# A recurrent cell's closing half-steps: three products of split parts become one f32 product on a whole state

**Profile.** The page is one execution under the profiler, slowest core; times in us unless marked ns, Lnnn a source line. Parts: engine busy times, 40 slices in busy tenths (PEclk is TensorE's granted clock), DMA queues, the critical chain, the costliest instruction groups (busy, mean ns, idle before and its releaser), DMA issues.

```text
span 2160.9 us, 37573 instructions
## 1 busy us (share of the span) xinstructions
PE 2093.5 (97%) x10632; PEld 1734.9 (80%) x10632; DVE 1782.5 (82%) x5276; ACT 1249.4 (58%) x2084; POOL 1074.4 (50%) x865
## 2 busy tenths in 40 slices
PE   7888799999999999999999999999999999999998
PEld 6877799987777777777777777777777777777778
DVE  7999899998777778777778777777877777787787
ACT  1000111115777777777777777777777777777776
POOL 0000033334666666666666666666666666666664
PEclk9999999999999999999999999999999999999999
DMA  9999999997342333234233323423332342333320
GB/s 409 430 430 431 427 414 429 428 430 283 129 162 97 121 138 129 97 127 164 97 121 136 131 97 127 165 97 121 137 130 97 124 167 97 121 132 136 108 87 12
DMA packets 76703, 416.67 MB, mean 193 GB/s; under 512 B 4088, under 2 KB 4216, under 8 KB 55304
## 3 DMA queue, kind: packets, MB, share of 16 engines
q1 hardware_dynamic: 76680, 416.40, 49.7%
HBM read 415.04 MB, written 1.34 MB: 193 GB/s over the span
## 4 chain that ended last, share of the span: by engine, by line
PE 84%; DMA 9%; DVE 5%; issue 1%; ACT 1%; POOL 0%; SPq 0%; DVEq 0%
DMA pair_buf<-in_pair 9%; PE xg_ps L450 5%; PE xg_ps L452 4%; PE xg_ps L451 4%; PE u_ps L450 4%; PE r_ps L451 4%; PE u_ps L452 4%; PE r_ps L452 4%; PE r_ps L450 4%; PE u_ps L451 4%; PE r_ps L456 4%; PE u_ps L456 4%; PE hg_ps L460 4%; PE hg_ps L456 4%; PE r_ps L460 4%; PE u_ps L460 4%
## 5 line engine op out<-in xcount | busy, mean ns | idle before, releaser
L319 POOL TENSOR_TENSOR x_lo<-pair_buf,x_hi 128x512 fp32r<-128x512 f32 (+1 forms) x394 | 501.0, 1271 | 626.4 <-ACT x_hi L663 626.4
L347 POOL TENSOR_TENSOR ua<-u,att_bc 128x512 f32<-128x512 f32 (+1 forms) x399 | 506.8, 1270 | 31.8 <-ACT u L654 31.8
L645 ACT ACTIVATE xg_ps<-xg_ps,w_nat 128x512 f32<-128x512 f32 (+1 forms) x399 | 259.9, 651 | 366.8 <-PE xg_ps L452 366.7
L819 DVE SCALAR_TENSOR_TENSOR keep<-ua,h_ps 128x512 f32<-128x512 f32 (+1 forms) x398 | 268.3, 674 | 235.9 <-POOL ua L347 233.9
L840 DVE TENSOR_TENSOR h_lo<-h_ps,h_hi 128x512 fp32r<-128x512 f32 (+1 forms) x397 | 269.8, 679 | 80.5 <-ACT h_hi L659 59.6
L654 ACT ACTIVATE u<-u_ps,gate_bias 128x512 f32<-128x512 f32 (+1 forms) x410 | 278.3, 679 | 88.9 <-PE u_ps L460 88.9
L649 ACT ACTIVATE r<-r_ps,gate_bias 128x512 f32<-128x512 f32 (+1 forms) x410 | 278.1, 678 | 79.3 <-PE r_ps L460 60.1
L835 DVE SCALAR_TENSOR_TENSOR xg_ps<-hg_ps,w_nat,r 128x512 f32<-128x512 f32 (+1 forms) x399 | 293.9, 736 | 1.4 <-PE xg_ps L478 0.8
L829 DVE TENSOR_TENSOR h_ps<-xg_ps,keep 128x512 f32<-128x512 f32 (+1 forms) x396 | 272.2, 687 | 13.5
L824 DVE TENSOR_TENSOR xg_ps<-ua,xg_ps 128x512 f32<-128x512 f32 (+1 forms) x399 | 269.8, 676 | 4.1 <-ACT xg_ps L645 4.1
L415 PE MATMUL h_ps<-w_att,pair_buf 128*128 128x129 f32 x1600 | 226.0, 285 | 35.8 <-DMA pair_buf<-in_pair 35.4
(11 more groups left out here) (111 smaller groups left out, 4186.6 us busy)
## 6 DMA issues: line engine op xcount, KB each, us to landing
pair_buf<-in_pair SPq DMA_DIRECT2D x70, 2560.0 KB, 17.6
pair_buf<-in_pair SPq DMA_DIRECT2D x78, 1280.0 KB, 8.7
att_bc<-att_dram SPq DMA_DIRECT2D x77, 1280.0 KB, 7.0
pair_buf<-in_pair SPq DMA_DIRECT2D x10, 1536.0 KB, 13.3
pair_buf<-in_pair SPq DMA_DIRECT2D x10, 1024.0 KB, 15.2
att_bc<-att_dram SPq DMA_DIRECT2D x1, 768.0 KB, 5.5
w_nat<-in_w_all SPq DMA_DIRECT2D x1, 515.5 KB, 26.6
att_dram<-attT_lo SPq DMA_DIRECT2D x2, 256.0 KB
```

The lines of the kernel that those rows point to most:

```text
L319: nc.gpsimd.tensor_tensor(x_lo[s][:, cols], x[:, cols], x_hi[s][:, cols].bitcast(F32), ALU.subtract)\
L347: nc.gpsimd.tensor_tensor(ua_sb[q][:, cols], u_sb[q][:, cols], att_bc[g][:, c, t % TC, cols], ALU.mult)\
```

**Timings so far.**

| what | value |
|---|---|
| time, median of 3 runs | 2162.08 us (2161.76 to 2163.53) |
| the profiled execution's own time | 2162.75 us |
| its span | 2160.9 us |
| PE busy | 2093.5 us (97%) |
| VectorE (DVE) busy | 1782.5 us (82%) |
| ScalarE (ACT) busy | 1249.4 us (58%) |
| GpSimd (POOL) busy | 1074.4 us (50%) |
| granted TensorE clock | 0.998 |

**Computes.**

```python
def step(h, xs):
    xu_t, xr_t, xg_t, a_t = xs          # products of history_states with xu_w, xr_w, xg_w
    u = jax.nn.sigmoid(xu_t + h @ hu_w.T + hu_b) * a_t
    r = jax.nn.sigmoid(xr_t + h @ hr_w.T + hr_b)
    g = jnp.tanh(xg_t + r * (h @ hg_w.T + hg_b))
    h = (1.0 - u) * h + u * g
    return (h, None)
...
out = jnp.concatenate([h, targets[:, 0]], axis=-1) @ ln2_w.T + ln2_b
```

**Change tried.** From the third half-step on, the state of group 2 is written to `h_fin[1]` in SBUF rather than to PSUM, it is read there by `keep_part`, and PE multiplies it whole, in f32, with the unsplit weights `w_nat`. The rounding and the low part are left out in all the closing half-steps. The first two of them still take their products from parts. The PE order of the three gates is r, candidate, u, where it was r, the high products of u, the candidate, the low product of u.

```diff
+            def whole_state(dst, w, cols, start):
+                return nc.tensor.matmul(dst[:, cols], w_nat[:, w * P:(w + 1) * P], h_fin[1][:, cols], start=start,
+                                        stop=True, skip_group_check=True)
+
+            def gates_of_whole_state(n, q, cols):
+                pe.wait_ge(h_done, n - MAIN)
+                whole_state(r_ps, HR, cols, False).then_inc(r_mm, 1)
+                pe.wait_ge(rg_done, n)
+                whole_state(hg_ps, HG, cols, True).then_inc(g_mm, 1)
+                whole_state(u_ps[q], HU, cols, False).then_inc(u_mm, 1)
...
             for e in range(2 * SOLO):
                 n, q, k = LAST + e, e % 2, e // 2
-                gates_of_state(n, 1 - q, 1, SIDE[q], n - 2 if e > 1 else LAST - 1)
+                if e < 2:
+                    gates_of_state(n, 1 - q, 1, SIDE[q], LAST - 1)
+                else:
+                    gates_of_whole_state(n, 1 - q, SIDE[q])
...
                 update_gate(n, 1 - q, 1 - q, SIDE[q])
-                if 0 < e < 2 * SOLO - 1:
-                    round_state(1, SIDE[1 - q], n - 1 - MAIN + 2)
...
                 reset_state(n, 1 - q, SIDE[q])
-                if 0 < e < 2 * SOLO - 1:
-                    low_state(1, SIDE[1 - q], n - 1)
-                keep_part(n, 1 - q, h_ps[1], SIDE[q], n - MAIN)
+                keep_part(n, 1 - q, h_ps[1] if e < 2 else h_fin[1], SIDE[q], n - MAIN)
                 new_part(n, 1 - q, SIDE[q])
-                state(n, 1 - q, h_fin[1] if e >= 2 * SOLO - 2 else h_ps[1], SIDE[q])
+                state(n, 1 - q, h_fin[1], SIDE[q])
```

**Predicted.** The prediction took a 2.48 us loop per half-step (history products, tanh, multiplication, new state, next reset) to bind. 4 x 0.25 + 14 x 0.1 less small savings gave about 1.5 us longer: 2163.6 us, range 2161.2 to 2166.6.

**Effect.** New time over old: 1.0015, so close to no change.

The kernel after took 2165.42 us (median of 22 runs, 2165.11 to 2166.47) beside 2162.1 us for the kernel before (22 runs, 2161.67 to 2163.53). The ratio is 1.0015, with an interval of 1.0009 to 1.0021: 3.3 us longer, a small loss that is clear of the noise.

What follows compares the result with a forecast made beforehand.

Steps and rivals of the forecast that it cites:

- Nothing on the path was removed: Closing half-steps of group 2: rounding and low part of the state run in gaps, so dropping them shortens no loop link.
- Four half-steps with final products grow by 0.25 us each: Closing halves also holding group 1's final products (0.44 us): PE binds already, so longer f32 products add about 0.25 us each.
- 14 other half-steps grow by about 0.1 us each: Remaining changed closing halves: a later update gate delays the kept part, so each may lengthen by about 0.1 us.
- The lateness: Closing halves: the update gate comes 0.24 us later, and with it GpSimd's weighting and the kept part.
- Small savings, taken off the sum: Closing part: unspecified savings subtracted from 4 x 0.25 + 14 x 0.1, leaving about 1.5 us longer.
- The collision: Closing halves: kept part with both inputs in SBUF collides with GpSimd's subtraction; 0.5 us per half, 2171 us.

**Why the prediction was near in time and wrong in its cause.**

**The main cause.** The change moved the state of the closing half-steps from PSUM to SBUF, so the kept part on VectorE, (update gate - 1) x state, has both its inputs in SBUF. In 14 of these half-steps GpSimd subtracts two SBUF operands at that very moment, to make the low part of the history for a later half-step, and VectorE is held until it is done: 0.93 us in place of 0.42 us. In the traces the closing part became 3.40 us longer. With GpSimd's subtraction cut to 8 of 256 columns, and everything else as after, it was only 0.89 us longer than before, so 2.51 of the 3.40 us go when the holding goes. With the f32 products kept and the state read from PSUM it was 1.16 us longer; with the state in SBUF and the split products of before, where the low part of the state is held as well, it was 4.24 us longer, though PE did nothing new. The timed runs, each against the kernel before as timed with it, stand in the same order: 3.3 us over before for the change (ratio 1.0015, 1.0009 to 1.0021), 0.6 and 1.2 us with the holding taken away in either way (both intervals include no difference), and 4.3 us with the SBUF state alone (1.0011 to 1.0029). The division of the 3.40 us rests on one trace of each kernel; the intervals of the timed runs are too wide for it.

The Trainium skill, page "SBUF — State Buffer", sections "SBUF: two separate sides" and "Who interferes with whom", states that a VectorE instruction with two SBUF inputs contends with a GpSimd instruction that reads SBUF, and that the one that starts first has the pair of ports they share for the whole instruction. The traces agree: the kept part starts 0.07 us or so behind the subtraction and ends 0.28 us after the subtraction's end (2132.00 + 0.73 = 2132.73, and 2132.08 + 0.93 = 2133.01), and with the order turned round, in the kernel with the SBUF state alone, it was GpSimd's subtraction that grew, from 0.74 to 0.91 us.

**Nothing on the path was removed: right.** The prediction said that the rounding and the low part of the state lie in gaps and are no links of the loop of history products, tanh, multiplication, new state and reset. Without them, and with the holding away, the half-steps without final products were 2.48 or 2.49 us, as before: taking them out bought nothing.

**Four half-steps with final products grow by 0.25 us each, since PE binds there: right with nothing held.** The final products, 0.44 us on PE, make group 1's output. With GpSimd's subtraction cut, these half-steps went from 2.57 or 2.58 to 2.80 us, 0.22 us each, 0.89 us in all, and the chain of waits through them is PE's own work. A half's three f32 products took 3 x 0.43 us on the chain, the nine products of parts before 9 x 0.12 us.

**14 other half-steps grow by about 0.1 us each: wrong in its reason.** These are the changed half-steps without final products, not the 14 with the subtraction beside them. The step that failed is that the update gate, 0.24 us later, would push the kept part past the tanh, because the kept part ended only 0.16 us ahead of the multiplication. The lateness was right: the kept part started 0.58 us ahead of the multiplication before and 0.34 us ahead with GpSimd's subtraction cut (2139.03 and 2139.37). But these half-steps did not grow at all: the tanh ended at 2139.34, and the multiplication started 0.03 us later. The record of the kept part, 0.43 us long, overlaps that of the multiplication behind it by 0.09 us, so there was that much more slack. What did lengthen the half-steps was the held kept part.

**Small savings, taken off the sum: not shown.** The terms of 0.25 and 0.1 us add up to 2.4 us, and the prediction took off 0.9 us without a row for it. With nothing held, the growth of the four half-steps with final products, 0.89 us, was all of the 0.89 us that the closing part grew by, so no run shows a saving.

**The collision was named, as the unlikely way to be slower, at 0.5 us per half-step and 2171 us: there, but sized wrongly.** The kept part did take 0.51 us more, 14 times, 7.1 us in all, and the time lost was 2.5 us. The cycle through update gate, weighting, kept part, reset and the next products of the same half spans two half-steps and contains one kept part, so only half of the 7.1 us can count, some 3.6 us in seven pairs of half-steps. Against the kernel with the subtraction cut, four pairs grew by 0.48 to 0.50 us, and three that hold final products by only 0.17 to 0.19 us. With the holding, pairs lasted 5.45 to 5.47 us with and without final products (one of the seven took 5.77 us): in those three, PE's final products ran beside the wait and cost nothing more.

The time came out inside the predicted range, 2161.2 to 2166.6 us, by luck: the sum held nothing for the holding, which made most of the loss. The predicted 1.5 us was less than half of the 3.3 us, because a cost that came in all 14 half-steps stood in the prediction as a small chance, 0.11 for any time more than 0.2% longer.

**How much the late update gate matters** was tried with its product ahead of the candidate's. That gave back 0.74 us in the trace (the timed runs were 2.5 us over before), not the nearly 2 us expected, because ScalarE takes the update gate behind the tanh, the reset gate and a rounding; that chain, with the same held kept part in it, still lasts 5.27 us for two half-steps.

**What to carry to other kernels.**

Before an operand is moved from PSUM to SBUF, look in the timeline for what GpSimd does while the VectorE instruction that reads it runs: if that instruction will have two SBUF inputs and GpSimd reads SBUF beside it, one of them can be held until the other is done, as happened here in 14 half-steps. One trace often holds the control: the same instruction, with the same neighbour and the operand in the other memory, or with the neighbour gone. A delay inside a cycle is then shared by as many steps as the cycle spans, so find the cycle before multiplying.

**What was not expected of the hardware.**

- With the state in SBUF and the split products of before, the holding goes both ways within one half-step: VectorE's low part was held by GpSimd's weighting (0.59 in place of 0.42 us), GpSimd's subtraction by that low part (0.91 in place of 0.74 us), and VectorE's kept part by that subtraction (0.95 in place of 0.42 us). Only the middle one had not been expected.
- A held VectorE instruction ended 0.28 us after GpSimd's, both for the kept part and for the low part, and not the 0.42 us later that it takes alone. What it does in the other 0.14 us no trace shows.
- One f32 product on PE lasts 0.59 us in the timeline for 256 columns, but several in succession take 0.43 us of the chain each, and each is recorded as two matmuls. It is 3.6 times a product of rounded parts (0.12 us), so one whole product costs more than the three products of parts that it replaces (0.36 us).
